# A graph layer on one core: two loads and two stores move to ScalarE's queue, two adjacency blocks are interleaved in another order, and later steps are spread

**Profile.** How to read it: one execution, slowest core, us unless ns; L and a number is a source line. 1 busy time by engine, 2 the same in 40 slices (tenths; PEclk the granted TensorE clock), 3 DMA queues, 4 the chain that set the end, 5 groups by cost and what they waited for, 6 DMA issues and landing times.

```text
span 446.2 us, 5606 instructions
## 1 busy us (share of the span) xinstructions
PE 424.2 (95%) x2057; PEld 352.9 (79%) x2057; DVE 353.5 (79%) x421; ACT 207.3 (46%) x265; POOL 113.1 (25%) x107
## 2 busy tenths in 40 slices
PE   6699899997999799999999999999999999999995
PEld 4587577685898688888888888888888888888884
DVE  5587798987968957769797797969878797969934
ACT  2664466666445145427342643426344453426311
POOL 3456386631021023304400312005100132005020
PEclk9899999999899899999999999999999999999999
DMA  8789999999642444553655464544745355554401
GB/s 260 243 270 310 308 298 301 317 302 295 220 154 94 115 169 143 188 176 121 223 162 171 139 214 163 185 146 142 242 163 201 103 194 184 188 187 140 145 1 47
DMA packets 25770, 85.03 MB, mean 191 GB/s; under 512 B 2832, under 2 KB 4368, under 8 KB 25744
## 3 DMA queue, kind: packets, MB, share of 16 engines
q1 hardware_dynamic: 23440, 76.29, 50.2%
q0 software_dynamic: 2304, 8.39, 9.1%
HBM read 80.48 MB, written 4.19 MB: 190 GB/s over the span
## 4 chain that ended last, share of the span: by engine, by line
PE 69%; DVE 13%; DMA 9%; issue 3%; ACT 3%; POOL 2%; SPq 0%; DVEq 0%; ACTq 0%; POOLq 0%
PE banks L552 19%; PE banks L554 18%; PE banks L553 18%; PE banks L578 10%; DMA adj_raw<-adj_in 8%; DVE adj_lo L412 4%; DVE total L424 3%; ACT adj_hi L279 2%; PE banks L602 1%; PE banks L569 1%; DVE stats L375 1%; ACT h_row L282 1%; POOL rstd L203 1%; DMA x_sb<-x_in 1%; POOL shift L204 1%
## 5 line engine op out<-in xcount | busy, mean ns | idle before, releaser
L412 DVE TENSOR_TENSOR adj_lo<-adj_raw,adj_hi 128x1024 fp32r<-128x1024 f32 x127 | 164.8, 1298 | 75.4 <-ACT adj_hi L279 75.0
L552 PE MATMUL banks<-adj_hi,h_hi 128*128 128x512 f32 x508 | 202.1, 398 | 11.3 <-DVE adj_lo L412 8.3
L279 ACT ACTIVATE adj_hi<-adj_raw 128x1024 fp32r<-128x1024 f32 x127 | 134.3, 1057 | 161.8 <-PE banks L554 141.3
L554 PE MATMUL banks<-adj_lo,h_hi 128*128 128x512 f32 x508 | 199.4, 392 | 0.0
L553 PE MATMUL banks<-adj_hi,h_lo 128*128 128x512 f32 x508 | 199.4, 392 | 0.0
L424 DVE TENSOR_TENSOR total<-total,adj_raw 128x1024 f32<-128x1024 f32 x104 | 126.4, 1216 | 0.0
L552 PEld LDWEIGHTS banks<-adj_hi,h_hi 128*128 128x128 f32 x508 | 96.3, 190 | 35.5 <-DVE adj_lo L412 9.3
L554 PEld LDWEIGHTS banks<-adj_lo,h_hi 128*128 128x128 f32 x508 | 96.1, 189 | 20.7
L553 PEld LDWEIGHTS banks<-adj_hi,h_lo 128*128 128x128 f32 x508 | 96.2, 189 | 18.6
L246 POOL TENSOR_TENSOR x_sb<-x_sb,own 128x1024 f32<-128x1024 f32 x7 | 39.0, 5573 | 173.3 <-ACT own L342 173.3
L282 ACT ACTIVATE h_row<-x_sb,shift,rstd 128x256 f32<-128x256 f32 x62 | 32.8, 588 | 21.6 <-POOL shift L209 21.6
(11 more groups left out here) (67 smaller groups left out, 270.6 us busy)
## 6 DMA issues: line engine op xcount, KB each, us to landing
adj_raw<-adj_in SPq DMA_DIRECT2D x127, 512.0 KB, 3.4
total_dma<-adj_in POOLq DMA_DIRECT2D x16, 512.0 KB, 8.4
x_sb<-x_in SPq DMA_DIRECT2D x15, 256.0 KB, 7.7
rows_out<-x_sb SPq DMA_DIRECT2D x7, 512.0 KB, 5.0
adj_raw<-adj_in SPq DMA_DIRECT2D x2, 256.0 KB, 3.3
rows_out<-x_sb SPq DMA_DIRECT2D x4, 128.0 KB, 1.8
x_sb<-x_in SPq DMA_DIRECT2D x2, 128.0 KB, 2.7
w_raw<-w_neigh SPq DMA_DIRECT2D x1, 256.0 KB, 5.9
```

Of the source, the lines that this page charges most:

```text
L279: nc.scalar.activation(adj_hi[:, r, :, :], adj_raw[:, r, :, :], ACT.Copy).then_inc(s_hi, 1)
L412: nc.vector.tensor_tensor(adj_lo[:, r, :, :], adj_raw[:, r, :, :], adj_hi[:, r, :, :].bitcast(F32), ALU.subtract).then_inc(s_lo, 1)
L552: nc.tensor.matmul(bank, h_hi[:, j, feats], adj_hi[:, r, a, :], start=first, stop=False)
L554: done = nc.tensor.matmul(bank, h_hi[:, j, feats], adj_lo[:, r, a, :], start=False, stop=last)
```

**Old kernel.**

| what | value |
|---|---|
| median of 3 runs | 448.98 us (448.11 to 449.23) |
| profiled execution | 448.25 us, span 446.2 us |
| busy in the span | TensorE 424.2 (95%), VectorE 353.5 (79%), ScalarE 207.3 (46%), GpSimd 113.1 (25%) |
| granted TensorE clock, mean | 0.988 |
| moved by transfers | 85.03 MB, mean 191 GB/s; 293 to 321 GB/s from 30 to 100 us |
| units 0 to 31 (first matmul to first matmul of unit 32) | until 110.60 us |
| units 32 to 127 and the tail | 110.60 to 446.2 us |

**Reference program.**

```python
def reference(x, adj, W_neigh, b_neigh, W_self, b_self):      # x 4096x256, adj 4096x4096, fp32
    h = jnp.maximum(_layernorm(x, axis=-1), 0.0)
    deg = jnp.sum(adj, axis=1, keepdims=True) + 1e-05
    out = (adj / deg) @ h @ W_neigh.T + b_neigh + h @ W_self.T + b_self
    return x + jax.nn.relu(out)
```

**Patch.** On ScalarE's queue, x tile 1 and the x pair 1 are loaded, and the last block's tiles 2 and 3 are stored. The interleaving ends at s = 27: s = 28 and 29 are block 0's last two units, 30 and 31 block 1's. The accumulating transfers fall from 16 to 14, and one is issued for every 2.5 units instead of every 2; VectorE adds the rest. In the start, unit 0's second half and unit 1 are converted before h pair 1 is made, and TensorE takes the products of unit 0 in the order high-high, low adjacency, low h. `turn`, the self product (its own table `own_at`), `weigh`, `sum_degrees` (now one unit behind `weigh` instead of one ahead), `degrees`, the joining of sums and the block products get new places. `w_hi` and `w_lo` are made at s = 29 and 30 instead of 20 and 21. Of the last block's four tiles, 0 and 1 are finished by ScalarE (relu) and GpSimd (+ x), 2 and 3 by VectorE. The rest is this:

```diff
-    order = [(s % 2, s // 2) for s in range(2 * U)] + [(s // U, s % U) for s in range(2 * U, S)]
+    order = [(s % 2, s // 2) for s in range(2 * U - 4)] + [(q, u) for q in range(2) for u in range(U - 2, U)]
+    order += [(s // U, s % U) for s in range(2 * U, S)]
-    by_dma = [(q, u) for u in range(U) for q in range(2) if u % 2 != q]
+    by_dma = [(0, 0), (1, 0)] + [(1 - u % 2, u) for u in range(1, U - 3)]
-    turn_at = [32, 39, 46] + [16 * q + 8 for q in range(3, Q)]
-    weigh_at = [36, 43, 52] + [16 * (q + 1) + 2 for q in range(3, Q)]
+    turn_at = [32, 43, 53, 62] + [16 * q + 8 for q in range(4, Q)]
+    own_at = [36, 47, 57, 66] + [16 * q + 11 for q in range(4, Q)]
+    weigh_at = [38, 49, 59, 68] + [16 * (q + 1) + 2 for q in range(4, Q)]
+    degrees_at = [w + 1 for w in weigh_at[:-1]]
+    product_at = [32, 42, 52] + [last_unit[q] + 3 for q in range(3, Q)]
+    norm_at = [0, 0, 2, 3] + [2 * p - 4 for p in range(4, PAIRS)]
+    make_at = [0, 1, 3] + [2 * p - 2 for p in range(3, PAIRS - 1)] + [2 * PAIRS - 5]
+    split_at = [0, 1, 3] + [2 * p - 1 for p in range(3, PAIRS - 1)] + [2 * PAIRS - 4]
+    sums_at = [38, 45, 54, 64] + last_unit[4:]
...
-            sp.dma_start(x_sb[:, 1, :], x[:, 1, :]).then_inc(s_x1, 16)
             sp.dma_start(adj_raw[:, 0, 1, :], adj[0, 0, :, 1, :]).then_inc(s_raw[0], 16)
-            load_x(1)
             load_unit(1)
...
-            for b in range(UI):
+            for b in range(2):
                 row = slice((Q - 1) * UI + b, (Q - 1) * UI + b + 1)
-                sp.wait_ge(s_last, UI + b + 1)
+                sp.wait_ge(s_tail[b], 1)
                 sp.dma_start(out[:, row, :], x_sb[:, row, :]).then_inc(s_out, 16)
...
-                pool.wait_ge(s_used, 2 * n + 1)
+                pool.wait_ge(s_used, 5 * n // 2 + 2)
...
-                if s % 2 == 0 and s // 2 + 2 < PAIRS:
-                    p = s // 2 + 2
-                    norm(p + 1, slice(2 * p, 2 * p + 2), p + 2)
-                if s % 2 == 1 and s // 2 < len(by_dma):
-                    add_unit(s // 2)
+                for p in range(1, PAIRS):
+                    if s == norm_at[p]:
+                        norm(p)
+                for n in range(len(by_dma)):
+                    if s == 5 * n // 2 + 5:
+                        add_unit(n)
...
+            add_bias(Q - 1)
+            for t in range(2):
+                row = (Q - 1) * UI + t
+                pool.wait_ge(s_relu, Q + t)
+                nc.gpsimd.tensor_tensor(x_sb[:, row, :], x_sb[:, row, :], own[:, t, :], ALU.add).then_inc(s_tail[t], 1)
...
+            nc.scalar.dma_start(x_sb[:, 1, :], x[:, 1, :]).then_inc(s_x1, 16)
+            nc.scalar.dma_start(x_sb[:, 2:4, :], x[:, 2:4, :]).then_inc(s_x[1], 16)
             first_half_unit(0)
             first_split(0)
+            first_half_unit(1)
             first_split(1)
-            first_half_unit(1)
-            make_h(1)
...
-                if s == 20:
+                if s == 29:
                     act.wait_ge(s_w, 32)
...
-                    if s == turn_at[q] + 6:
+                    if s == own_at[q] + 4:
                         take_own(q)
-                    if q != 1 and s == last_unit[q] + 3 or q == 1 and s == weigh_at[0] + 4:
+                    if s == product_at[q]:
                         product_high(q)
...
+            for t in range(2):
+                act.wait_ge(s_last, t + 1)
+                nc.scalar.activation(own[:, t, :], own[:, t, :], ACT.Relu).then_inc(s_relu, 1)
+            for b in range(2, UI):
+                row = slice((Q - 1) * UI + b, (Q - 1) * UI + b + 1)
+                act.wait_ge(s_tail[b], 1)
+                nc.scalar.dma_start(out[:, row, :], x_sb[:, row, :]).then_inc(s_out, 16)
...
+            first_half_unit(0)
             first_scaled(1)
             first_low(0)
-            first_half_unit(0)
+            pair_statistics(1)
             first_low(1)
             first_half_unit(1)
-            pair_statistics(1)
-            add_unit(0)
             split_unit(1)
...
-                if s == 21:
+                if s == 30:
                     dve.wait_ge(s_whi, 1)
...
-                    if q >= 2 and s == last_unit[q] or q < 2 and s == weigh_at[q] - 2:
+                    if s == sums_at[q]:
                         join_sums(q)
-                    if s == weigh_at[q] + 3:
+                    if s == weigh_at[q] + 4:
                         degrees(q)
...
-                    if s == turn_at[q] + 2:
+                    if s == own_at[q]:
                         own_product(q)
-                    if s == weigh_at[q] - 1:
-                        sum_degrees(q)
                     if s == weigh_at[q]:
                         weigh(q)
+                    if q < Q - 1 and s == degrees_at[q]:
+                        sum_degrees(q)
```

More of the change, by code:

```diff
@@ L30, in gnn_layer @@
     assert U * UJ == T and Q * UI == T and F == 2 * P and Q % 2 == 0 and Q == 8 and U == 16
[L33 removed]
+    order = [(s % 2, s // 2) for s in range(2 * U - 4)] + [(q, u) for q in range(2) for u in range(U - 2, U)]
+    order += [(s // U, s % U) for s in range(2 * U, S)]
     last_unit = [max(s for s in range(S) if order[s][0] == q) for q in range(Q)]
     PAIRS = T // 2
[L37 removed]
+    by_dma = [(0, 0), (1, 0)] + [(1 - u % 2, u) for u in range(1, U - 3)]
     by_vector = [order[s] not in by_dma for s in range(S)]
     vector_added = [sum(by_vector[:s + 1]) for s in range(S)]
[L42 to L43 removed]
+    first_added = [min(s for s in range(S) if order[s][0] == q and by_vector[s]) for q in range(Q)]
+    turn_at = [32, 43, 53, 62] + [16 * q + 8 for q in range(4, Q)]
[7 more added lines that the diff above has]
+    sums_at = [38, 45, 54, 64] + last_unit[4:]
     with ExitStack() as ctx:
@@ L133, in gnn_layer @@
         s_final = sem("rows_final")
-        s_last = sem("last_block_step")
+        s_last = sem("last_rows_joined")
+        s_tail = [sem(f"last_rows_final{b}") for b in range(UI)]
         s_out = sem("out_stored")
@@ L226, in add_unit, with norm @@
+            def norm(p):
+                cols = slice(2 * p, 2 * p + 2)
+                scale_of(cols, p + 2)
+                minus_means(cols)
+                shift_of(cols, p + 2, p)
             def add_unit(n):
                 q, u = by_dma[n]
-                pool.wait_ge(s_used, 2 * n + 1)
+                pool.wait_ge(s_used, 5 * n // 2 + 2)
                 if n >= 2:
@@ L251, in _ @@
             pool.wait_ge(s_consts, 3)
-            first_norm(0)
-            first_norm(1)
-            first_shift()
+            scale_of(slice(0, 1), 1)
+            scale_of(slice(1, 2), 2)
+            minus_means(slice(0, 2))
+            shift_of(slice(0, 2), 2, 0)
             pool.wait_ge(s_zero, 1)
@@ L342, in relu @@
                 nc.scalar.activation(own[:, :, :], own[:, :, :], ACT.Relu).then_inc(s_relu, 1)
+            nc.scalar.dma_start(x_sb[:, 1, :], x[:, 1, :]).then_inc(s_x1, 16)
+            nc.scalar.dma_start(x_sb[:, 2:4, :], x[:, 2:4, :]).then_inc(s_x[1], 16)
             first_half_unit(0)
             first_split(0)
+            first_half_unit(1)
             first_split(1)
-            first_half_unit(1)
-            make_h(1)
             for s in range(1, S):
                 split_unit(s)
[L351 to L354, removed]
-                if s == 20:
+                for p in range(1, PAIRS):
+                    if s == make_at[p]:
+                        make_h(p)
+                    if s == split_at[p]:
+                        split_h(p)
+                if s == 29:
                     act.wait_ge(s_w, 32)
@@ L417, in add_unit @@
                 q, u = order[s]
[L418 removed]
+                if s == first_added[q]:
                     if q >= 3:
@@ L471, in _ @@
             first_scaled(0)
+            first_half_unit(0)
             first_scaled(1)
             first_low(0)
-            first_half_unit(0)
+            pair_statistics(1)
             first_low(1)
             first_half_unit(1)
-            pair_statistics(1)
-            add_unit(0)
             split_unit(1)
-            pair_statistics(2)
             for s in range(2, S):
-                if s % 2 == 0 and s < T:
-                    split_h(s // 2)
+                if s < T and (s % 2 == 0 and s < T - 2 or s == T - 3):
+                    split_h(order[s][1])
                 split_unit(s)
-                if s % 2 == 0 and s // 2 + 2 < PAIRS:
-                    pair_statistics(s // 2 + 2)
+                for p in range(2, PAIRS):
+                    if s == norm_at[p]:
+                        pair_statistics(p)
                 if by_vector[s]:
                     add_unit(s)
-                if s == 21:
+                if s == 30:
                     dve.wait_ge(s_whi, 1)
@@ L513, in _ @@
                                                in1=own[:, t, :], op0=ALU.mult, op1=ALU.add).then_inc(s_last, 1)
-            for t in range(UI):
+            for t in range(2, UI):
```

(12 more changed lines are left out.)

39 lines of the change are left out of this document (14 added, 25 removed).

**After the run.** New time over old: 0.9684, so faster.

The changed kernel takes 435.88 us (median of 4 runs, 434.89 to 436.27) against 449.11 of before in the same runs: ratio 0.9684, interval 0.9648 to 0.972, so about 13 us less. I forecast 432.6, in a range of 429 to 438. The profiled execution takes 436.03 us, its span is 434.0 of it: 12.2 less than before's 446.2, where 16.4 were forecast.

A forecast was written before the change was run, and what follows sets the result against it. Transfers were taken to set the early pace, beside clock drops and waits; start 4.0, pace 4.4, handover 1.3, clock 1.7 and block 1 5.0 made 16.4 off 448.25, 431.9, plus 0.7 for the median: 432.6 us, range 429 to 438.

The forecast's parts named there:

- the rival of the stalled handover: Units 26 to 32: the handover still stalls over 2 us in one piece, the clock falls; 435.3 us, chance 0.13.
- Start: Units 1 to 4: unit 1 at 10.6, unit 4 at 20.9 by pair 2's chain, 4.0 us before today's 24.88.
- Pace: Units 8 to 26: fewer transfer-added bytes, so 2.83 us a unit instead of 3.07; 4.4 us.
- ring and landing times, not bytes: Rival for interleaved blocks: ring of four and landing times keep the pace at 3.07; 437.0 us, chance 0.17.
- Handover: Units 26 to 32: unit 32 starts at 100.9, with 1.8 us of stall remaining; 1.3 us gained.
- VectorE's sum of 21.2 us: VectorE's listed work from unit 26 to block 0's `p_lo`, used to put unit 32 at 100.9.
- Clock at unit 32: With a gap under 1.9 us the clock stays, unit 32 takes about 3.5 us instead of 5.23; 1.7 us.
- Block 1: Units 33 to 60: the self product's 3.2 us `ht_lo` wait and its 1.8 us slowdown go; 5.0 us.
- Blocks 4 to 7: These blocks do the same work one unit later; nothing gained.
- Sums behind the weighing: VectorE idles 3.0 us at `degrees` for TensorE's later sum, covered by 6.6 us; cost nothing.
- Tail: Last four tiles: rows 2 and 3 -0.7 us, row 1 between -0.7 and +1.0; taken as 0.
- the forecast's last sentence on them: Tail: by the skill's exclusion rule GpSimd would start only behind VectorE's last tiles, making the tail some 0.4 us longer.

The follow-up runs named there:

- the kernel with only the spread places: The kernel before with only the new places of transposes, self product, weighing, degree sums, joining and block product: 444.07 us, ratio 0.9895.
- the fastest kernel: Changed kernel with early statistics, sparser accumulating transfers, x pairs two units earlier, block 0's product at step 31, weights' split at 34: 425.96 us.
- the two edits: On the changed kernel: statistics one unit earlier (436.74 us alone) and GpSimd's 14 accumulating transfers left out (435.0 us alone); together 426.9 us.

**Why the prediction was right, and where its steps failed.**

The time lay in the range and the change is faster, by terms that partly failed. It lay outside the forecast's own 430.5 to 434.5. At unit 33 the kernel was 5.5 us ahead of before where 11.4 were forecast; behind it 6.8 came where 5.0 were forecast. Nearest by time is the rival of the stalled handover (435.3), by another mechanism: two waits of 1.5 and 1.6 us, and a clock that stayed.

- **Start, 4.0 forecast, 0.7 measured at unit 8.** The failing step is the walk of pair 2's chain to unit 4 at 20.9. It is the right chain, but its pieces were 1.6 us longer: `adj_lo` of unit 2 ready at 14.75, not 14.0, GpSimd's steps 2.65 us, not 2.1, and 0.3 in small pieces. And I let the 1.8 us of clock loss go; the 1.95 us wait at unit 4 brought it back (unit 4 takes 4.42 us instead of 2.73). With the statistics of pairs 2 and 3 one step earlier unit 4 started at 20.90, unit 8 at 31.78, the forecast numbers: that this chain sets the start is shown.
- **Pace, 4.4 forecast, 4.3 measured, for half a reason.** I read the transfer share of 1.04 and a byte sum that matched 3.07 exactly, and took both as proof that bytes set the pace. The match proves little: the share was measured in the same stretch, and the transfers' time over their share of the time gives the time back, whatever set it. And the 3.07 itself is a mean of two paces, 3.46 us from unit 8 to 14 and 2.88 from 14 to 26, at nearly the same share:

```profile
35.79:56.55 20.76, 17.57 (x74) 13.05 (x72) 14.74 (x24) 9.82 (x14) 10.09 (x15) 1.00 1.05 310
56.55:91.12 34.57, 34.16 (x145) 26.64 (x145) 31.94 (x54) 22.04 (x31) 24.52 (x31) 1.00 1.03 310
```

After the change the LayerNorm loop through GpSimd and the transfers were about equally tight. From unit 4 to 26 six profiles in which this loop is as changed (the one without accumulating transfers among them) give 2.87 to 2.90 us a unit. That units 8 to 26 gave just the forecast 2.83 is luck: unit 4 ran at the low clock, TensorE fell behind the loop and caught up at its own 2.72. With the old order and the old tail, the same program up to unit 27, the clock stayed at unit 4, unit 8 came at 33.53 and 33.91, the pace was 2.90 and 2.92, and unit 26 came at 85.73 and 86.44 all the same. So start and pace are one term: at unit 26 8.4 us were forecast and 5.0 came. From unit 1 to 26 it takes 75.6 us, against 76.2 before and 72.1 forecast; no kernel had the new start with the old rhythm of accumulating transfers, so how much of the 5.0 the sparser rhythm gave is open. Whether the rival "ring and landing times, not bytes" was partly right was not separated. The sentence that GpSimd's steps pass fewer waits and so do not come later was beside the point: they were on the loop themselves.
- **Handover, 1.3 forecast, -1.1 measured.** Units 26 to 32 take 20.61 us, against 19.48 before and 18.2 forecast. VectorE's sum of 21.2 us was taken as if it never waited. It waited for ScalarE, which stood for GpSimd before pairs 14 and 15, so that unit 28 was late and the load of unit 32, issued only when VectorE had added unit 28, came late:

```profile
93.05 1.23 DVE total L446
94.35 8.18 DMA adj_raw<-adj_in
102.56 1.07 ACT adj_hi L292
```

  With the statistics one unit earlier unit 28 waits for nothing, and units 26 to 32 take 18.30 us (18.21 with the x pairs earlier and the old rhythm), the forecast 18.2.
- **Clock at unit 32, 1.7 forecast, 1.6 measured** (3.65 us instead of 5.23 to unit 33). The condition, that the clock stays with a gap under 1.9 us, did not hold: it fell behind 1.82 and 1.86 us at this unit in two other kernels, and stayed behind 2.10 in a third. The term came partly by luck.
- **Block 1, 5.0 forecast, 5.3 measured**, and shown alone by the kernel with only the spread places.
- **Blocks 4 to 7, nothing forecast, 1.0 measured.** The self product stood 3.12 us before; one unit later it takes 2.87. The row was in the trace: in the chain of before one such product read

```profile
266.24 3.12 PE banks L578 x24
```

- **Sums behind the weighing, nothing forecast.** VectorE waited for TensorE's sums 2.8 to 2.9 us in each of the blocks 2 to 6, where 3.0 were forecast, not at all in blocks 0 and 1, and 7.6 before the tail. Between unit 33 and the tail TensorE waited for nothing. The cover held.
- **Tail, 0 forecast, 0.5 measured.** GpSimd's two additions took 1.59 us in all and ended before VectorE's last tile. They did not start only behind VectorE's tiles, as the forecast's last sentence on them has it: the second started at 430.55, VectorE's last at 430.80, and that one took 0.94 us instead of 0.42. So VectorE ended its last tile 0.1 us sooner after unit 127 than before, not 0.7. The rest is the stores: with two on each queue the last issue ended 0.38 us behind the last tile, instead of 0.84 with four on SP.

The sum: 0.7 + 4.3 - 1.1 + 1.6 + 5.3 + 1.0 + 0.5 = 12.3 against 12.2 of the spans, by rounding.

**What to carry to other kernels.**

A byte sum that meets the measured pace does not show that bytes are the pace, nor does a transfer share of 1: the fastest kernel has it and never waits. Follow every loop that closes over the same number of units (statistics, small steps on a slow engine, the engine that waits for them, the ring) and price each, above all those that the change leaves alone. When one limit is lifted and nothing moves, lift the next together with it before calling the first one harmless: here the two edits gave 9 us together where each alone gave 0 and 1. And a load that needs no free buffer should not stand in a queue behind one that does.

**What was unexpected of the hardware.**

The length of a single wait did not tell whether TensorE's clock would fall. It stayed at 1.00 behind 2.22 us (unit 16 with statistics one unit earlier), 2.10 (unit 32 with the old tail), 2.03 (unit 16 with early statistics and sparser transfers) and 1.93 (unit 14 before), and fell to the lower level behind 1.95 and 1.91 (unit 4 changed, and in its repetition), 1.86 and 1.82 (unit 32 with earlier x loads and with the old order) and 2.94 (unit 24 with early statistics and sparser transfers, granted clock 0.61 behind it). Even the same unit of the same program went either way: behind unit 4's wait the changed kernel had 0.62 (above), the one with the old tail 1.00:

```profile
22.87 0.47 PE L562 MATMUL banks<-adj_hi,h_hi 128*128 128x512 f32 x1 [1.94 <-DVE adj_lo L423]
...
22.80:27.00 4.20, 4.13 (x18) 3.48 (x19) 4.17 (x8) 2.07 (x3) 3.17 (x3) 1.00 0.38 128
```

In this kernel waits between 1.8 and 2.2 us thus went either way, for reasons that no run here shows; each fall cost 1.6 to 1.7 us.

GpSimd's four small steps on 128 x 2 elements took 1.5 us where VectorE stood idle (39.39 to 40.86 in the changed kernel) and 4.3 beside its subtractions and additions, which made the smallest work of the kernel part of its slowest loop. The 1.66 us of the forecast's row were not quite undisturbed: its first step ran beside a copy on VectorE.
